# A new order of TensorE's blocks in a windowed-attention and convolution kernel

**Profiler page.** How to read it: one execution, slowest core, us unless ns; L and a number is a source line. 1 busy time by engine, 2 the same in 40 slices (tenths; PEclk the granted TensorE clock), 3 DMA queues, 4 the chain that set the end, 5 groups by cost and what they waited for, 6 DMA issues and landing times.

```text
span 1978.8 us, 59930 instructions
## 1 busy us (share of the span) xinstructions
PE 1937.6 (98%) x25558; PEld 1430.2 (72%) x25558; DVE 1498.1 (76%) x3195; ACT 1051.9 (53%) x2123; POOL 1131.9 (57%) x868
## 2 busy tenths in 40 slices
PE   5899999999999999999999999999999999999997
PEld 2577777777777777777777777777777777777776
DVE  5877777777777777777777777777777777777772
ACT  4555555555555555555555555555555555555541
POOL 2556565655565656565655656565556565656562
PEclk8999999999999999999999999999999999999999
DMA  2133333333333333333333333333333333323333
GB/s 91 39 85 92 85 93 86 94 86 94 86 95 85 95 81 97 82 89 90 92 88 84 95 83 93 86 93 86 94 86 94 86 94 83 97 80 92 87 83 106
DMA packets 100239, 174.54 MB, mean 88 GB/s; under 512 B 56227, under 2 KB 56678, under 8 KB 99846
## 3 DMA queue, kind: packets, MB, share of 16 engines
q1 hardware_dynamic: 99974, 170.71, 32.1%
HBM read 31.54 MB, written 28.31 MB: 30 GB/s over the span
## 4 chain that ended last, share of the span: by engine, by line
PE 96%; DVE 1%; DMA 1%; SPq 1%; ACT 1%; issue 0%; POOLq 0%; POOL 0%; DVEq 0%; ACTq 0%
PE psum L1131 38%; PE psum L965 9%; PE psum L922 6%; PE psum L1017 4%; PE psum L1077 4%; PE psum L1002 4%; PE psum L1043 4%; PE psum L910 4%; PE psum L1029 4%; PE psum L1079 3%; PE psum L1078 3%; PE psum L986 3%; PE psum L896 2%; PE psum L1059 2%; PE psum L1060 2%; PE psum L1070 2%
## 5 line engine op out<-in xcount | busy, mean ns | idle before, releaser
L827 POOL TENSOR_TENSOR max_diag<-row_max,consts 128x768 bf16<-128x768 f32 x192 | 290.0, 1531 | 363.0 <-DVE row_max L637 363.0
L1131 PE MATMUL psum<-y_a,w_a 128*96 128x384 f32 x1728 | 389.2, 352 | 5.0 <-DMA y_c<-y_low 3.7
L1131 PE MATMUL psum<-y_b,w_b 128*96 128x384 f32 x1728 | 361.2, 344 | 0.0
L1131 PEld LDWEIGHTS psum<-y_a,w_a 128*96 128x96 f32 x1728 | 259.1, 163 | 90.5 <-issue 63.4
L837 POOL TENSOR_TENSOR x_l<-x,x_h 96x768 fp32r<-96x768 f32 x96 | 173.6, 1808 | 248.2 <-ACT x_h L474 248.2
L1131 PEld LDWEIGHTS psum<-y_b,w_b 128*96 128x96 f32 x1728 | 275.2, 162 | 24.4
L863 POOL TENSOR_TENSOR x<-x,positive 96x384 f32<-96x384 f32 x192 | 193.1, 1006 | 167.8 <-DVE x L729 167.8
L647 DVE RECIPROCAL r_sum<-psum 128x384 f32<-128x384 f32 x96 | 245.5, 2557 | 41.1 <-PE psum L1029 41.1
L637 DVE TENSOR_REDUCE row_max<-psum 128x12 f32<-128x768 f32 x192 | 183.7, 957 | 109.3 <-PE psum L965 98.3
L465 ACT ACTIVATE e_sb<-psum 128x768 f32<-128x768 f32 x192 | 155.8, 811 | 206.4 <-PE psum L1017 206.4
L500 ACT ACTIVATE positive<-psum 96x384 f32<-96x384 f32 x192 | 93.4, 487 | 279.3 <-PE psum L1131 279.3
(11 more groups left out here) (107 smaller groups left out, 4248.1 us busy)
## 6 DMA issues: line engine op xcount, KB each, us to landing
y_b<-y_a SPq DMA_DIRECT2D x96, 367.5 KB, 3.4
x_in<-in_x SPq DMA_DIRECT2D x96, 288.0 KB, 3.2
out<-x SPq DMA_DIRECT2D x96, 288.0 KB, 2.6
y_a<-y_low SPq DMA_DIRECT2D x96, 122.5 KB, 2.7
y_b<-y_low SPq DMA_DIRECT2D x96, 122.5 KB, 2.6
y_c<-y_low SPq DMA_DIRECT2D x96, 122.5 KB, 2.5
y_c<-y_low SPq DMA_DIRECT2D x96, 122.4 KB, 2.4
y_c<-y_low SPq DMA_DIRECT2D x96, 122.2 KB, 2.3
```

The source lines that it names most:

```text
L827: nc.gpsimd.tensor_tensor(max_diag[:, r, :], row_max[:, r].unsqueeze(2).broadcast_to([128, 12, N]), samepos[:, :].unsqueeze(1).broadcast_t ...
L1131: mm = nc.tensor.matmul(bank(BK_CONV2[j], slice(0, C), slice(0, HALF)), weights, rhs, start=(m == 0), stop=(m == 2 * TAPS + 2))
```

**Starting point.**

- median of 3 runs: 1985.03 us
- the profiled execution: 1980.54 us, span 1978.8 us
- TensorE matmul (PE) busy: 1937.6 us (98%)
- VectorE (DVE) busy: 1498.1 us (76%)
- GpSimd (POOL) busy: 1131.9 us (57%)
- ScalarE (ACT) busy: 1051.9 us (53%)
- granted TensorE clock, mean: 0.994
- chain that ended last: PE 96%, DVE 1%, DMA 1%, SPq 1%, ACT 1%

**Reference program.**

```python
xn = (xw - mu) / sqrt(var + EPS) * ln_w                  # per token, over 96 channels
q, k, v = split(xn @ qkv_w.T + qkv_b)                    # 4 heads x 16
scores = einsum('bhnd,bhmd->bhnm', q, k) / 4 + bias      # bias: 64 x 64 for all windows
o = softmax(scores) @ v
x = x + (o @ proj_w.T + proj_b)
a, b = split(conv1x1(x, cw1) + cb1)                      # 96 -> 2 x 96
y = pad_edge(a * sigmoid(b))
y = conv3x3(y, cw2) + cb2
return x + leaky_relu(y, 0.1)
```

**Modification.** On TensorE the bias products that open the score banks become blocks of their own (`scores_bias`, `transposed_bias`), both halves of them side by side, followed by both halves of the score tiles. The sums and the product with v, and the high and low parts of q and k, also stand side by side. PSUM banks are given out anew, the bodies of the other engines are put in another order, BEHIND gets new distances, and the waits follow from these.

```diff
-        BK_T1, BK_T2 = (7, 5), (5, 4)
-        BK_Q, BK_K, BK_V = 4, 6, 3
-        BK_S, BK_ST = (0, 2), (0, 0)
-        BK_SUM, BK_PV = 1, 4
-        BK_PROJ = (3, 2)
-        BK_C1_B, BK_C1_A = (6, 1), (0, 7)
-        BK_CONV2 = (6, 2)
+        BK_T1, BK_T2 = (6, 5), (4, 5)
+        BK_Q, BK_K, BK_V = 4, 7, 6
+        BK_S, BK_ST = (4, 0), (2, 0)
+        BK_SUM, BK_PV = 7, 3
+        BK_PROJ = (2, 3)
+        BK_C1_B, BK_C1_A = (3, 0), (1, 1)
+        BK_CONV2 = (0, 2)
 
         BEHIND = dict(
-            ldx=0, T1=4, bn=2, aggr=2, var=2, rstd=2, shift=2, norm0=4, T2_0=5, xnh0=5, xnl0=3, norm1=5,
-            T2_1=5, xnh1=5, xnl1=3, QKh=5, QKl=5, V=5, qh=5, kh=5, ql=3, kl=3, khead=3, qheadh=6, qheadl=3,
-            vh=5, S0=6, max0=4, diag0=3, STa0=6, STd0=6, exp0=6, S1=6, max1=4, diag1=3, STa1=6, STd1=6,
-            exp1=6, SUM=6, PV=6, recip=4, on=4, oh=5, ol=5, projh=7, projl=7, x2=5, x2h=7, x2l=5, C1b_0=7,
-            C1a_0=7, gate0=7, y0=5, C1b_1=7, C1a_1=8, gate1=8, y1=5, side=5, ya=8, ylow=5, halh=4, hall=4,
-            stk=5, cv0=10, cv1=10, cv2=10, cv3=10, cv4=10, cv5=10, relu0=10, leaky0=8, add0=8, relu1=10,
-            leaky1=8, add1=8, st=7)
-        LONGEST = 10
+            ldx=0, T1=1, bn=1, aggr=1, var=1, rstd=0, shift=0, norm0=1, T2_0=2, xnh0=2, xnl0=2, norm1=1,
+            T2_1=2, xnh1=2, xnl1=2, QKh=2, QKl=2, V=3, qh=2, kh=2, ql=3, kl=2, khead=3, qheadh=2, qheadl=1,
+            vh=3, Sb0=3, St0=3, max0=3, diag0=2, STb0=3, STt0=3, STd0=3, exp0=3, Sb1=3, St1=3, max1=3,
+            diag1=2, STb1=3, STt1=3, STd1=3, exp1=3, SUM=4, PV=4, recip=4, on=4, oh=4, ol=4, projh=4, projl=4,
+            x2=4, x2h=4, x2l=3, C1b_0=5, C1a_0=5, gate0=5, y0=6, C1b_1=5, C1a_1=5, gate1=4, y1=5, side=6,
+            ya=5, ylow=5, halh=5, hall=5, stk=6, cv0=7, cv1=8, cv2=8, cv3=8, cv4=8, cv5=8, relu0=7, leaky0=8,
+            add0=7, relu1=7, leaky1=8, add1=7, st=8)
+        LONGEST = 8
...
             def body(turn, phase):
+                gates(turn, phase, 0)
+                xn_high(turn, phase, 0)
+                xn_high(turn, phase, 1)
+                v_out(turn, phase)
+                exponential(turn, phase, 1)
+                exponential(turn, phase, 0)
+                q_high(turn, phase)
+                k_high(turn, phase)
+                x2_high(turn, phase)
+                positive_part(turn, phase, 0)
                 normalise(turn, phase, 1)
-                gates(turn, phase, 1)
+                q_by_head(turn, phase)
                 y_high(turn, phase)
-                xn_high(turn, phase, 0)
-                q_by_head(turn, phase)
-                xn_high(turn, phase, 1)
-                positive_part(turn, phase, 0)
-                exponential(turn, phase, 1)
-                x2_high(turn, phase)
-                exponential(turn, phase, 0)
-                k_high(turn, phase)
-                q_high(turn, phase)
-                v_out(turn, phase)
                 normalise(turn, phase, 0)
                 positive_part(turn, phase, 1)
-                gates(turn, phase, 0)
+                gates(turn, phase, 1)
 
             iterations(act, body)
...
             def body(turn, phase):
+                gated(turn, phase, 0)
+                sides(turn, phase)
+                q_low(turn, phase)
+                k_by_head(turn, phase)
+                slope(turn, phase, 0)
+                reciprocal(turn, phase)
                 maximum(turn, phase, 1)
+                o_normal(turn, phase)
                 maximum(turn, phase, 0)
+                slope(turn, phase, 1)
+                gated(turn, phase, 1)
+                xn_low(turn, phase, 0)
+                xn_low(turn, phase, 1)
                 o_high(turn, phase)
-                xn_low(turn, phase, 0)
                 o_low(turn, phase)
-                xn_low(turn, phase, 1)
-                slope(turn, phase, 0)
-                residual(turn, phase)
                 not_first(statistics, "bn", turn, phase)
                 not_first(aggregate, "aggr", turn, phase)
                 not_first(variance, "var", turn, phase)
                 k_low(turn, phase)
-                q_low(turn, phase)
-                reciprocal(turn, phase)
-                k_by_head(turn, phase)
-                slope(turn, phase, 1)
-                gated(turn, phase, 0)
-                o_normal(turn, phase)
-                gated(turn, phase, 1)
-                sides(turn, phase)
+                residual(turn, phase)
 
             iterations(dve, body)
...
             def body(turn, phase):
-                x2_low(turn, phase)
+                y_low_part(turn, phase)
+                add_out(turn, phase, 0)
+                diagonal(turn, phase, 1)
+                add_out(turn, phase, 1)
+                diagonal(turn, phase, 0)
                 not_first(inverse_deviation, "rstd", turn, phase)
                 not_first(mean_shift, "shift", turn, phase)
-                add_out(turn, phase, 0)
+                x2_low(turn, phase)
                 q_low_by_head(turn, phase)
-                add_out(turn, phase, 1)
-                diagonal(turn, phase, 1)
-                diagonal(turn, phase, 0)
-                y_low_part(turn, phase)
 
             iterations(pool, body)
...
-            def scores(turn, phase, j):
-
-                s = strip(turn, phase, BEHIND[f"S{j}"])
-                if not there(s):
-                    return
-                if j == 0:
-                    after(pe, gate_done[1], s - 2)
-                    after(pe, y_done[0], s - 2)
+            def scores_bias(turn, phase, j):
+
+                s = strip(turn, phase, BEHIND[f"Sb{j}"])
+                if not there(s):
+                    return
+                if j == 0:
+                    after(pe, norm_done[1], s + 1)
+                    after(pe, q_l_done, s)
                 if j == 1:
-                    after(pe, k_head_done, s)
-                    after(pe, slope_done[1], s - 5)
-                    after(pe, v_sb_done, s)
+                    after(pe, slope_done[0], s - 5)
                 if isinstance(s, int) and s == 0:
                     pe.wait_ge(bias_spread, 16 * 2 * 2)
                 for pair in range(2):
                     nc.tensor.matmul(bank(BK_S[j] + pair, slice(0, 128), slice(0, HALF)), scaled_pos[:, :],
                                      bias[:, 0:N].unsqueeze(1).broadcast_to([128, NB, N]), start=True, stop=False)
+
+            def scores(turn, phase, j):
+
+                s = strip(turn, phase, BEHIND[f"St{j}"])
+                if not there(s):
+                    return
+                if j == 1:
+                    after(pe, k_head_done, s)
                 tiles(BK_S[j], j, ((q_h, k_head),), True).then_inc(s_done[j], 1)
 
-            def scores_transposed(turn, phase, j):
-
-                s = strip(turn, phase, BEHIND[f"STa{j}"])
-                if not there(s):
-                    return
-                if j == 0:
-                    after(pe, exp_done[1], s)
+            def transposed_bias(turn, phase, j):
+
+                s = strip(turn, phase, BEHIND[f"STb{j}"])
+                if not there(s):
+                    return
+                if j == 0:
+                    after(pe, gate_done[0], s - 2)
+                    after(pe, slope_done[1], s - 5)
                 if j == 1:
-                    after(pe, max_done[0], s)
-                    after(pe, q_head_h_done, s)
-                    after(pe, q_head_l_done, s)
+                    after(pe, y_done[1], s - 2)
+                if isinstance(s, int) and s == 0:
+                    pe.wait_ge(bias_spread, 16 * 2 * 2)
                 for pair in range(2):
                     nc.tensor.matmul(bank(BK_ST[j] + pair, slice(0, 128), slice(0, HALF)), bias[:, :],
                                      scaled_pos[:, 0:N].unsqueeze(1).broadcast_to([128, NB, N]), start=True, stop=False)
+
+            def scores_transposed(turn, phase, j):
+
+                s = strip(turn, phase, BEHIND[f"STt{j}"])
+                if not there(s):
+                    return
+                if j == 0:
+                    after(pe, q_head_l_done, s)
                 tiles(BK_ST[j], j, ((k_h, q_head_h), (k_l, q_head_h), (k_h, q_head_l)), False).then_inc(st_tiles_done[j], 1)
...
-                after(pe, exp_done[0], s)
+                after(pe, k_l_done, s + 1)
...
-                after(pe, q_l_done, s + 1)
+                after(pe, x2_done, s - 1)
...
+                after(pe, exp_done[0], s + 1)
+                after(pe, gate_done[0], s - 1)
                 after(pe, o_h_done, s)
...
-                    after(pe, k_l_done, s + 2)
+                    after(pe, o_n_done, s + 1)
                 if j == 1:
-                    after(pe, r_sum_done, s + 1)
+                    after(pe, slope_done[0], s - 3)
+                    after(pe, max_done[1], s + 2)
+                    after(pe, x2_l_done, s)
...
-                    after(pe, x2_l_done, s)
```

(74 more changed lines are left out.)

**Effect.** The kernel now needs 7.8% more time.

The kernel after takes 2143.07 us, the median of 4 runs (2123.26 to 2146.97), against 1984.88 us before: a ratio of 1.0777, 95% interval 1.0709 to 1.0846. It is 158 us slower, where 1940 us was forecast: 45 us less than before. Its profiled execution took 2146.97 us.

A forecast was written before the change was run, and what follows sets the result against it. TensorE was taken to bound the kernel; seams alone gave about 1913 us, but with a long loop the likeliest period was 19.55 us: 96 are 1877 us, with 58 us of ramp and 5 us 1940 us, range 1903 to 1975.

The forecast's parts named there:

- Seven seams at 0.10 to 0.12 us, 0.75 us a strip: TensorE: about 15 changes of array tile shape a strip become about 8, saving 72 us over 96 strips.
- 58 us for them: Pipeline ramp: 58 us, against 60.7 before, added to 96 periods.
- 5 us between the span and the median: Whole run: 5 us between span and median, added to the periods and the ramp.
- A long loop over the other engines, 19.3 us, period 19.55: From transpose_in over VectorE, ScalarE, GpSimd and TensorE back: 19.3 us without handoffs, likeliest period 19.55 us.
- Durations taken from the profile before: Block times summed in the long loop, among them VectorE's variance 1.33 us and GpSimd's y_low 1.88 us.
- The strongest other side, 2000 us: Loop handoffs and VectorE's in-order reciprocal hold TensorE back 1 us a strip: period 20.2 us; chance of slower 0.08.

**Why the prediction was wrong.**

**The main cause is a loop over SyncE.** The new order puts the load of the next x behind all copies of y on SyncE, and puts y_high late on ScalarE and conv2's first piece ahead of the projection. This closes a loop of one strip: the halo copy of y_low, the stacking copies, the load of x, transpose_in, TensorE's blocks, and back to SyncE's copies by one of two ways. The chain takes one of them in 28 strips: conv2, ReLU, normalise, q_by_head and y_high. It takes the other in 64: the projection, the residual, x2_high on ScalarE, and x2_low and q_low_by_head, which stand ahead of y_low on GpSimd. A strip took 21.4 us on the mean, where TensorE's own body needs 19.1 (the mean strip once TensorE was the limit), and TensorE waited 176 us for x. Two edits that leave the amount of work untouched show it. With the load of x put back ahead of the copies of y_low the kernel took 2011.1 instead of 2143.1 us; the stacking copies, which conv2's first piece reads, still closed a shorter loop, and TensorE waited 72 us for them. With conv2's first piece behind the projection as well, so that 1.2 us of projection left the loop, it took 1931.7 us, a ratio of 0.9751 to the kernel before. The loop thus cost about 211 us (203 us by the ratios to the kernel before in the same series). The same move of the load alone, made in the kernel before, took that one to 2973.8 us.

**"Seven seams at 0.10 to 0.12 us, 0.75 us a strip": right in mechanism.** The prediction said that fewer changes (seams) between full-array matmuls and smaller tiles save time. With two seams put back where TensorE was the limit the kernel took 18 us more, 0.09 us a seam, and once the loop was loosened the strip took 19.1 us against 19.99, 0.9 us less. The timelines show the 15 seams a strip before and the 8 after that the prediction counted; seven at 0.09 us make 0.65 us, so some 0.25 us of the 0.9 come from elsewhere, and no run shows from where. Putting two seams back in kernels that a loop held did not price them: it changed the time by -8 us with only the load of x put back, and by 54 us where VectorE's k_head held the loop. What was missing from its sum is that the start and the end of the pipeline became about 40 us longer; the prediction set down 58 us for them, a little less than the 60.7 of before. (It also put 5 us between the span and the median, which are 6.2 apart in the kernel before.) The Trainium skill states in TensorEngine Tiling (Array Packing), section Key Properties, that changing the tiling mode drains TensorE; the 0.09 us a change in this case agrees with that.

**"A long loop over the other engines, 19.3 us, period 19.55": the step that failed.** The prediction looked for a loop and found the right stretch of it, from transpose_in over VectorE and ScalarE to y_low. But it followed y_low only along GpSimd, to add_out and the row maxima's diagonals, and not to SyncE, which takes y_low too and hands it on to the next iteration: in one strip 9.6 us from the end of y_low to the next transpose_in, two DMA landings and six issues, all in one queue in order. It never asked where the load of x had gone, though the text of the change says that it stands behind the copies. On GpSimd it also left out x2_low and q_low_by_head (2.01 us in the new order), which stand ahead of y_low and set its start in most strips. The loop that it did sum up never bound: in no trace of the new order, with or without the edits, does TensorE show a wait for the diagonals. The nearest to it came with y_high and y_low moved ahead as well: a loop from transpose_in over the statistics and the residual held that kernel at 19.4 us a strip and 1956.6 us in all, but it went on over k_head and the ReLU's slope to the score bias.

**Durations taken from the profile before.** The sum of the prediction took VectorE's variance at 1.33 us and GpSimd's y_low at 1.88; in the new order they take 0.33 and 1.57. k_head, which it left out, went the other way, from 0.50 to 2.17 us. What GpSimd and VectorE run beside each other changes with the order. In the kernel before, the variance's first instruction ended within 0.03 us of a GpSimd subtraction beside it, and in the new order nothing ran on GpSimd at that time. No run changed that alone.

**The strongest other side, 2000 us, was put down to handoffs and the reciprocal.** Its price was too low and its cause was another: the reciprocal takes 2.54 us (2.56 before) and is in the chain of 3 strips only.

**Part of the 211 us is the clock.** After the longer waits TensorE's granted clock fell: after a wait of 2.54 us it was 0.67 on the mean of the next 4.7 us, and the work from transpose_in to the residual, which lies in the loop, took longer for it. The mean granted clock was 0.963, and 0.983 with the loop loosened. With only two levels, 2 x (1 - 0.963) x 2145 = 159 us were at 1.2 GHz, against 2 x (1 - 0.983) x 1933 = 66 us; half of the difference, 46 us, is an estimate of the most that it can have cost. It follows from the waits; no run took the clock apart from them.

What stays open: why the start and the end of the pipeline are longer, and what the new order would bring with k_head away from GpSimd's work; neither was tried.

**What to carry to other kernels.**

When the order of blocks changes, follow each product to every engine that takes it, the DMA issuer included, and look for a path that comes back to the same block one iteration later: its length is a floor under the period, however busy TensorE was before. An in-order issuer makes a load wait for whatever the copies ahead of it wait for, so put loads that need only a free buffer ahead of copies that need fresh results. The distance in a table of pipeline stages counts in each engine's own body and says nothing about slack until the offset between the engines is added.

**What was not expected of the hardware.**

k_head, a VectorE multiply with both inputs in SBUF, took 0.50 us in the kernel before, where GpSimd was idle, 2.17 us in the kernel after, where it started 0.1 us behind a GpSimd subtraction of 1.84 us, and 3.70 us where a second GpSimd instruction followed that one. It ended 0.4 to 0.5 us after that subtraction in the one kernel, and after the second instruction (y_low) in the other. The Trainium skill states in SBUF — State Buffer, section Who interferes with whom, that such a VectorE instruction contends with a GpSimd instruction that reads SBUF, and that the lock is exclusive. The traces agree. They also show that two GpSimd instructions back to back can keep VectorE out for both, but need not: in the kernel after q_low_by_head followed the subtraction without a gap, and k_head ended 0.5 us into it. There q_low_by_head took 2.01 us on the mean, against 1.65 in the kernel before. What decides who comes first is not shown.

A load of 288 KB issued just ahead of small copies went with slower copies: the halo copies of y_low, 36.8 KB each, landed in a median of 2.8 us where they were issued 0.6 us behind the load, and in 1.9 us with the load behind them. In the kernel before the load is ahead of them too, but by 4.5 us, and they land in 1.9 us.
